# An attention and expert block on eight cores: the second expert layer with tokens on the partitions of its sums

## The chip, the cores and the metric

The kernel runs on the eight cores of one Trainium2 chip, one sequence of the batch on each core. The metric is the device time of the slowest core, in microseconds (us). A core has TensorE (PE in the profile, with its weight loads as PEld), VectorE (DVE), ScalarE (ACT), GpSimd (POOL) and SyncE (SP), which here only issues transfers.

## What is computed

Per core x has 512 tokens of 128 numbers. After two layer norms and a causal attention with 16 heads of 8, whose result is added to x, comes the expert part, on which the change acts:

```
gate = einsum('bsd,de->bse', x, W_gate)
kth  = top_k(gate, 2)[0][..., -1:]
mask = softmax(where(gate >= kth, gate, -inf), axis=-1)
h = relu(einsum('bsd,edh->bseh', x, W1) + b1)
y = einsum('bseh,ehd->bsed', h, W2) + b2
out = x1 + (y * mask[..., None]).mean(axis=-2)
```

Here x is the layer norm of x1, the attention's result. There are 8 experts, and h has 512 numbers for each token and expert. All experts are computed for all tokens; the mask is zero for six of the eight.

## The kernel before, in words

**Stages.** Attention goes through eight stages (half, g): two halves of 256 queries, and four groups of four heads. Each engine runs a list of steps of its own, made by `tensor_plan`, `scalar_plan`, `vector_plan` and `pool_plan`. The order is written out by hand: the tables TENSOR_AT, SCALAR_AT, VECTOR_AT and POOL_AT put a step after stage t and head h, and TENSOR_BY, SCALAR_BY, VECTOR_BY and POOL_BY put one before chunk n of the expert part. Steps that need a bank of PSUM for a short time (WORK_STEPS) take turns over two rings of banks, and each waits until the reader of the step before it in its bank is done.

**Expert part.** Its work is cut into 14 sums (SUMS): experts 0 to 4 for the first 256 tokens, then for the other 256, experts 5 and 6 for all 512, and expert 7 in two halves. Each sum has four chunks of 128 hidden numbers: 56 chunks, 48 of 256 tokens and 8 of 512.
- L1 (lines 1125 to 1127): the first layer of a chunk, three matmuls. The weights are split in a high part (fp32r) and a low part, as are the tokens; w_lo with x_hi, w_hi with x_lo and w_hi with x_hi are added up in a bank of PSUM, with hidden numbers on the partitions and tokens along the bank.
- HID: ScalarE (lines 757 and 761) or VectorE (lines 932 and 936) adds the bias, takes the maximum with 0, and does it twice, once rounded to fp32r (h_hi) and once in fp32 (hr). HID_ON gives VectorE 19 of the 56 chunks.
- HL (line 537): the low part, hr - h_hi, on GpSimd for 42 chunks and on VectorE for 14 (LO_ON).
- L2 (lines 1143, 1144 and 1146): the second layer, nine chunks behind the first (LAG). The stationary operand is a 128x128 block of W2 (w_lo, w_hi, w_hi) and the hidden values move, 256 or 512 columns. The sum of an expert stands in PSUM with the 128 outputs on the partitions and the tokens along the bank.
- CB (lines 951 and 955): VectorE adds b2 (a value per partition), multiplies by the expert's mask and adds the product to y_sum. The mask of a token must here be the same on all partitions, so the masks go from SBUF to memory and come back by a broadcast to 128 partitions (lines 575 to 583, on SP's queue): experts 0 and 1 (junk), then the other six (later_masks, tile p).
- OT (lines 971 and 959): at the end y_sum is turned, 128 tokens at a time, x1 is added, and SP's queue stores it (line 586).

Twelve buffers (RING) hold the hidden values in turn. L1 of chunk n + 10 is placed after L2 of chunk n. The weights come in eight transfers into two raw buffers; ScalarE or VectorE makes the high part and GpSimd the low part (line 644), the last four pieces of them by W_CHUNKS during the expert part. B1T turns b1 and b2, so that they stand on partitions. Other lines that the prediction names: 982 warms TensorE up with the identity at the start, 1102 is the gate (128 columns loaded, 8 moving), and 1091 the output projection (128 loaded, 128 moving, fp32, two records for each call).

The wait that the second layer has for a sum's bank, and its matmuls:

```
if m == 0: pe.wait_ge(exp_ready, NST)
elif m == 1: pe.wait_ge(o_copied, LAST + 1)
else: pe.wait_ge(*sum_read(m - 2))
```

Of the kernel before, what the change touches and what calls it, by code (L numbers as in the profile page):

```python
# [64 lines left out]
LO_ON = ["vector" if n % 4 == 1 else "gpsimd" for n in range(NCH)]  # L65
HID_ON = ["vector" if n < FILL or n % 4 == 3 else "scalar" for n in range(NCH)]
# [32 lines left out]
def slots():  # L99

    at, m = [], HG + LEAD
    for n, heads in enumerate(MX_HEADS):
# [15 lines left out]
VECTOR_AT = {("KP", 1): (0, 2), ("VP", 0): (0, 3), ("QP", 1): (0, 3), ("VP", 1): (1, 2), ("X1", 0, 0): (6, 0),  # L118
# [16 lines left out]
TENSOR_BY = {("NT", 7): 0, ("AT", 1): 2, ("WO", 1): 3, ("X2T", 1): 8, ("GT", 1): 10, ("MKT", 1): 15}  # L135
SCALAR_BY = {("AT", 1): 11, ("X2T", 1): 17, ("GE", 1): 22, ("MKT", 1): 27}
VECTOR_BY = {("NT", 7): 7, ("X1", 1, 0): 12, ("X1", 1, 1): 12, ("X1", 1, 2): 13, ("X1", 1, 3): 13, ("XN2", 1): 14,
             ("X2L", 1): 17, ("GT", 1): 19, ("GE", 1): 20}
# [5 lines left out]
        "scalar", "scalar", "scalar", "scalar"]  # L144

# [24 lines left out]
def tensor_plan():  # L170
# [25 lines left out]
    plan += [("OT", 0), ("OT", 1)]  # L196
# [3 lines left out]
def scalar_plan():  # L200
# [14 lines left out]
    for n in range(FILL + 1, NCH):  # L215
        plan += placed(SCALAR_BY, n)
        if HID_ON[n] == "scalar":
            plan.append(("HID", n))
        plan += split(W_CHUNKS, len(W_HEADS), n, "scalar")
    return by_heads(plan)  # L220


def vector_plan():
# [9 lines left out]
    plan += [("HL", n) for n in range(FILL - 1) if LO_ON[n] == "vector"] + [("NT", LAST - 1)]  # L233
    for n in range(FILL, NCH + LAG + 2):
# [4 lines left out]
        if 0 <= n - 1 < NCH and LO_ON[n - 1] == "vector":  # L239
            plan.append(("HL", n - 1))  # L240
# [3 lines left out]
    plan += [("OT", 0), ("OT", 1)]  # L244
# [3 lines left out]
def pool_plan():  # L248
# [7 lines left out]
    for n in range(NCH):  # L256
        plan += placed(POOL_BY, n)
        if LO_ON[n] == "gpsimd":
# [8 lines left out]
WORK_STEPS = ("B1T", "YT", "KP", "QP", "VP", "KS", "QS", "NMT", "NT", "AT", "WO", "X2T", "GT", "MKT", "OT")  # L267
# [27 lines left out]
def moe_block_kernel(nc, x, ln_w, ln_b, wqkv, wo, w_gate, w1, b1, w2, b2, out):  # L295
# [5 lines left out]
    masks = nc.dram_tensor("masks", [E, S], F32, kind="Internal").ap()  # L301

    with ExitStack() as ctx:
# [26 lines left out]
        b_s = sb("b_s", [E * C + E, P])  # L330
        b_t = sb("b_t", [P, E * C + E])
# [47 lines left out]
        later_masks = p_rows[:, (RING - 4) * S:(RING - 4 + E - 2) * S].rearrange("p (e s) -> p e s", s=S)  # L379
        mb = [junk[:, e, :] for e in range(2)] + [later_masks[:, e, :] for e in range(E - 2)]  # L380
# [14 lines left out]
        b_loaded = sem("b_loaded")  # L395
        consts_loaded = sem("consts_loaded")
# [10 lines left out]
        b_t_ready = sem("b_t_ready")  # L407

# [37 lines left out]
        masks_stored = sem("masks_stored")  # L446
        masks_loaded = [[sem(f"masks_loaded{half}{part}") for part in range(2)] for half in range(2)]
# [4 lines left out]
        h_lo_ready = {engine: sem(f"h_lo_ready_{engine}") for engine in ("gpsimd", "vector")}  # L452
        hidden_ready = {engine: sem(f"hidden_ready_{engine}") for engine in ("scalar", "vector")}
        l2_done = sem("l2_done")
        masked_ready = sem("masked_ready")
        y_ready = sem("y_ready")
        ob_ready = sem("ob_ready")
# [11 lines left out]
        def sum_read(n):  # L469

            n = min(n, len(SUMS) - 1)
            return (y_ready, n + 1) if SUMS[n][0] == 0 else (masked_ready, sum(e > 0 for e, _, _ in SUMS[:n + 1]))
# [8 lines left out]
        def work_read(step):  # L481
# [4 lines left out]
                "YT": (y_t_ready, n + 1),  # L486
                "KP": (kq_lo_ready, 2 * n + 1),
# [10 lines left out]
                "MKT": (m_t_ready, n + 1),  # L498
            }[k]
# [18 lines left out]

        def lo_done(n):
# [667 lines left out]
```

## Time and profile before

| | us |
|---|---|
| median of 3 runs (lowest to highest) | 126.36 (126.19 to 126.78) |
| the profiled execution | 125.36 |
| its span on core 4, first to last instruction | 123.6 |
| spans of the eight cores | 120.2 to 123.6 |

Busy in that span: TensorE 110.0 us in 847 matmuls, its weight loads 91.7 us, VectorE 99.4, ScalarE 79.0, GpSimd 89.8. The chip moved 8.07 MB for the core, 65 GB/s. A line of the trace is named by its line in the kernel, as L1143. A start is given in us from the beginning of the span. Matmuls are pipelined: one that takes 0.28 us can start every 0.12 us, so what a matmul costs is read from the distance of starts. In a timeline the second number is how long the group took from its first start to its last end.

### The profile page before, as it was taken

What the parts mean: (1) busy time and instruction counts of PE and PEld (TensorE: products, weight loads), DVE (VectorE), ACT (ScalarE), POOL (GpSimd) and SP (SyncE); (2) the same over time, 40 slices, a digit from 0 to 9 for tenths busy, and PEclk for the clock granted to TensorE, in tenths of its full rate; (3) what the DMA queues carried; (4) which work ended last, traced back from release to release, by engine and by line L of the source; (5) the groups of instructions that cost most, each with busy time, mean ns of one, the idle gap of its engine ahead of it and who ended that gap; (6) DMA issues with size and microseconds to landing.
All of it is one profiled execution on the core that took longest, in us unless ns stands there. A gap on an engine that the chain in (4) does not pass through costs nothing.

```text
span 123.6 us, 2762 instructions; the slowest of 8 cores (120.2 to 123.6 us)
## 1 busy us (share of the span) xinstructions
PE 110.0 (89%) x847; PEld 91.7 (74%) x847; DVE 99.4 (80%) x299; ACT 79.0 (64%) x186; POOL 89.8 (73%) x115
## 2 busy tenths in 40 slices
PE   4879989999999699999799999889798499999971
PEld 4767779886877457756667889689797488988860
DVE  5596979777999487796887768999991699899981
ACT  2215658866967877687575577795799368976200
POOL 7399939788878566648426825979999599999800
PEclk9999999999999999999999999999999999999998
DMA  2530010134643516150150257000019900000002
GB/s 85 134 129 0 11 35 11 48 102 131 200 123 100 156 38 152 27 166 0 23 152 3 34 104 185 22 0 3 11 33 63 229 14 0 0 5 0 0 0 85
DMA packets 10429, 8.07 MB, mean 65 GB/s; under 512 B 1144, under 2 KB 9392, under 8 KB 10416
## 3 DMA queue, kind: packets, MB, share of 16 engines
q1 hardware_dynamic: 9984, 7.71, 25.3%
q10 hardware_dynamic: 432, 0.20, 0.6%
q8 instruction: 7, 0.11, 0.4%
q14 instruction: 6, 0.05, 0.2%
HBM read 6.84 MB, written 0.28 MB: 58 GB/s over the span
## 4 chain that ended last, share of the span: by engine, by line
PE 65%; DVE 10%; DMA 8%; issue 7%; ACT 6%; SPq 2%; POOL 1%; ACTq 0%
PE pv_ps L1074 8%; PE shared L1032 7%; PE st_ps L1057 6%; PE shared L1125 5%; DMA w_raw<-in_w_dram 5%; PE shared L1127 4%; PE shared L1126 4%; PE pv_ps L1143 3%; PE pv_ps L1146 3%; DMA early<-in_x_dram 3%; PE pv_ps L1144 3%; PE st_ps L1146 2%; PE st_ps L1144 2%; PE st_ps L1143 2%; PE shared L971 2%
## 5 line engine op out<-in xcount | busy, mean ns | idle before, releaser
L844 DVE CUSTOM_DVE_ANT_0 junk<-shared,mask 128x128 f32<-128x128 f32 (+1 forms) x64 | 28.8, 488 | 6.9 <-PE shared L1032 5.1
L719 ACT ACTIVATE p<-st_ps 128x384 f32<-128x384 f32 (+1 forms) x48 | 24.4, 528 | 6.7 <-PE st_ps L1057 6.4
L638 POOL TENSOR_SCALAR_AFFINE_SELECT p<-p 128x256 f32<-128x256 f32 x32 | 13.4, 428 | 12.7 <-ACT p L719 12.6
L644 POOL TENSOR_TENSOR w_lo<-w_raw,w_hi 128x512 fp32r<-128x512 f32 x16 | 20.7, 1295 | 1.8 <-ACT w_hi L731 1.4
L1032 PE MATMUL shared<-kz,q 128*128 128x128 f32 (+1 forms) x64 | 20.4, 369 | 0.7 <-DVE qn L844 0.5
L1057 PE MATMUL st_ps<-q,kz 128*128 128x256 f32 x96 | 19.1, 281 | 0.0
L1057 PEld LDWEIGHTS st_ps<-q,kz 128*128 128x128 f32 x96 | 15.7, 189 | 3.2 <-ACT p L719 1.2
L537 POOL TENSOR_TENSOR kz<-p,kz 128x256 fp32r<-128x256 f32 (+1 forms) x15 | 14.7, 995 | 2.8 <-DVE p L936 2.8
L1125 PE MATMUL shared<-x,w_lo 128*128 128x256 f32 (+1 forms) x44 | 14.0, 318 | 2.1 <-DVE p L936 1.5
L1032 PEld LDWEIGHTS shared<-kz,q 128*128 128x128 f32 x64 | 10.6, 189 | 5.2 <-issue 3.9
L757 ACT ACTIVATE kz<-shared,b_t 128x256 fp32r<-128x256 f32 (+1 forms) x17 | 8.6, 503 | 8.8 <-PE shared L1127 8.8
L1074 PE MATMUL pv_ps<-p,v_op 128*32 128x256 f32 (+1 forms) x192 | 13.0, 354 | 0.4 <-ACT o_sb L726 0.4
L1127 PE MATMUL shared<-x,w_hi 128*128 128x256 f32 (+1 forms) x44 | 13.0, 295 | 0.0
L1126 PE MATMUL shared<-x,w_hi 128*128 128x256 f32 (+1 forms) x44 | 13.0, 294 | 0.0
L537 POOL TENSOR_TENSOR kq<-p,q 128x256 fp32r<-128x256 f32 (+1 forms) x12 | 11.2, 954 | 1.7 <-DVE p L936 1.7
L537 POOL TENSOR_TENSOR kz<-early,kz 128x256 fp32r<-128x256 f32 x15 | 12.3, 841 | 0.0
L1125 PEld LDWEIGHTS shared<-x,w_lo 128*128 128x128 f32 x44 | 8.3, 188 | 3.6 <-DVE p L936 2.3
L955 DVE TENSOR_TENSOR attn<-attn,o_sb 128x256 f32<-128x256 f32 (+1 forms) x12 | 8.7, 727 | 0.4
L761 ACT ACTIVATE p<-shared,b_t 128x256 f32<-128x256 f32 (+1 forms) x17 | 9.0, 531 | 0.0
L1126 PEld LDWEIGHTS shared<-x,w_hi 128*128 128x128 f32 x44 | 8.3, 189 | 0.2
L982 PE MATMUL st_ps<-ident 128*128 128x128 f32 x34 | 7.0, 377 | 1.6 <-POOL ident L598 1.6
L1127 PEld LDWEIGHTS shared<-x,w_hi 128*128 128x128 f32 x44 | 8.3, 188 | 0.2
(143 smaller groups left out, 303.3 us busy)
## 6 DMA issues: line engine op xcount, KB each, us to landing
w_raw<-in_w_dram SPq DMA_DIRECT2D x8, 512.0 KB, 4.5
p<-masks SPq DMA_DIRECT2D x2, 768.0 KB, 9.1
kz<-x SPq DMA_DIRECT2D x24, 32.0 KB, 1.9
junk<-masks SPq DMA_DIRECT2D x2, 256.0 KB, 6.5
early<-in_x_dram SPq DMA_DIRECT2D x2, 128.0 KB, 3.2
out_dram<-xr SPq DMA_DIRECT2D x2, 128.0 KB, 1.9
wqkv_s<-in_wqkv_dram ACTq DMA_DIRECT2D x1, 192.0 KB, 3.1
wo_s<-in_wo_dram SPq DMA_DIRECT2D x1, 64.0 KB, 3.4
```

The lines of the kernel that those rows point to most:

```text
L537: engine.tensor_tensor(h_lo[n % RING][:, 0:tokens], hr[n % RING][:, 0:tokens], h_hi[n % RING][:, 0:tokens].bitcast(F32), ALU.subtract).the ...
L638: g.affine_select(out=v, in_=v, compare_op=ALU.is_ge, fill=0.0, base=0, pattern=[[0, 2], [1, P]], channel_multiplier=-1).then_inc(p_masked, 1)
L644: g.tensor_tensor(w_lo[:, n, part], w_raw[:, at % WRAW, part], w_hi[:, n, part].bitcast(F32), ALU.subtract).then_inc(w_lo_ready, 1)
L719: a.activation(p[:, s % 2, h, 4 * u:4 * u + w // P, :].rearrange("p b q -> p (b q)"), st_ps[:, n % 2, 0:w], ACT.Exp, scale=scale).then_inc ...
L761: a.activation(hr[n % RING][:, 0:tokens], l1_banks[L1_BANK[n]][:, 0:tokens], ACT.Relu, bias=b_t[:, e * C + c:e * C + c + 1]).then_inc(hidd ...
L844: last = v.tensor_tensor_reduce(out=junk[:, n % 2, at:at + w], in0=bank_of(step)[:, at:at + w], in1=mask[:, S - w:S], op0=ALU.add, op1=ALU ...
L1032: last = t.matmul(bank_of(step)[:, at:at + w], q1[:, g, i * P:(i + 1) * P], kz[:, g, h, 0:w], start=True, stop=True)
L1057: last = t.matmul(st_ps[:, n % 2, at:at + tiles * P], kz[:, g, h, j * P:(j + 1) * P], q2[:, s % 2, first:first + tiles * P], start=True, s ...
L1074: last = t.matmul(pv_ps[R * h:R * h + R, s % 2, first:first + tiles * P], v_op[:, j, HG * g + h, :], p[:, s % 2, h, 4 * u + at // P:4 * u ...
L1125: t.matmul(bank, w1_of(w_lo, e, c), x2_hi[:, cols], start=True, stop=False)
L1126: t.matmul(bank, w1_of(w_hi, e, c), x2_lo[:, cols], start=False, stop=False)
L1127: t.matmul(bank, w1_of(w_hi, e, c), x2_hi[:, cols], start=False, stop=True).then_inc(l1_filled, 1)
```

## The change

The second layer changes sides. The hidden values, 128 tokens at a time, are now the stationary operand and a 128x128 block of W2 moves. A sum then has the tokens on the partitions and the 128 outputs along the bank. A unit (m, i, c) is sum m, token tile i and chunk c, three matmuls; the units of a sum go tile by tile, and the four places of its chunks share them evenly. The mask of a token is now one value per partition (m_tok), so CB is one operation for each tile of 128 tokens that adds the product straight to x1. The trip of the masks through memory, y_sum and its transposes are gone, and x1 is stored, tile 3 by ScalarE's queue.

VectorE's chunks no longer add the bias: with max(h + b, 0) = max(h, -b) + b they take max(h, -b), once rounded and once minus the rounded value, both from PSUM. So their low part needs neither hr nor HL. The missing b times W2 does not depend on the token: BC sums it for each expert and half on TensorE, CT turns it and adds b2, and BM multiplies it by the masks and adds it to x1. VectorE now takes 25 chunks, and GpSimd makes the low part of ScalarE's 31.

```diff
-LO_ON = ["vector" if n % 4 == 1 else "gpsimd" for n in range(NCH)]
-HID_ON = ["vector" if n < FILL or n % 4 == 3 else "scalar" for n in range(NCH)]
+HID_ON = ["vector" if n < FILL or n % 8 in (1, 4, 7) else "scalar" for n in range(NCH)]
+def shifted(e, half):
+    return [c for m, (other, first, tokens) in enumerate(SUMS) if other == e and first <= half * HALF < first + tokens
+            for c in range(C) if HID_ON[C * m + c] == "vector"]
...
 TENSOR_AT: + ("BC", 0): (5, 0), ("BC", 1): (6, 0)
 VECTOR_AT: + ("B1T",): (4, 1), ("BC", 0): (5, 0), ("BC", 1): (6, 0)
 TENSOR_BY: + ("BC", 2): 0, ("BC", 3): 38, ("CT",): 43, ("BM", 0): 46, ("BM", 1): 49
 VECTOR_BY: + ("BC", 2): 8, ("BC", 3): 47, ("CT",): 52, ("BM", 0): 57, ("BM", 1): 60
...
-        plan.append(("L2", n))
+        m, part = divmod(n, C)
+        tiles = tiles_of(*SUMS[m][1:])
+        units = [("L2", m, i, c) for i in tiles for c in range(C)]
+        plan += units[part * len(tiles):part * len(tiles) + len(tiles)]
...
-            for half in range(2):
-                sp.wait_ge(m_t_ready, half + 1)
-                sp.dma_start(masks[:, cols], m_t[:, cols]).then_inc(masks_stored, 16)
-                sp.wait_ge(masks_stored, 16 * (half + 1))
-                for part, (first, to) in enumerate(((0, junk), (2, later_masks))):
...
-                    sp.dma_start(to[:, :, cols], source).then_inc(masks_loaded[half][part], 16)
+            for tiles in ((0, 1), (2,)):
+                sp.wait_ge(acc_ready, acc_last(tiles))
+                sp.dma_start(out_t[:, tiles[0]:tiles[-1] + 1, :], x1[:, tiles[0]:tiles[-1] + 1, :]).then_inc(out_stored, 16)
...
+                elif k == "STORE":
+                    act.wait_ge(acc_ready, acc_last((3,)))
+                    act.dma_start(out_t[:, 3, :], x1[:, 3, :]).then_inc(out_stored, 16)
...
                     if n >= RING:
-                        act.wait_ge(l2_done, n - RING + 1)
+                        act.wait_ge(l2_done, l2_ended(n - RING))
...
-                    v.tensor_scalar(h_hi[n % RING][:, 0:tokens], l1_banks[L1_BANK[n]][:, 0:tokens], b_t[:, e * C + c:e * C + c + 1], 0.0,
-                                    ALU.add, ALU.max).then_inc(hidden_ready["vector"], 1)
...
+                    v.tensor_scalar(h_hi[n % RING][:, 0:tokens], l1_banks[L1_BANK[n]][:, 0:tokens], b_neg[:, e * C + c:e * C + c + 1], None,
+                                    ALU.max).then_inc(hidden_ready["vector"], 1)
+                    dve.wait_ge(*hi_done(n))
+                    v.scalar_tensor_tensor(out=h_lo[n % RING][:, 0:tokens], in0=l1_banks[L1_BANK[n]][:, 0:tokens],
+                                           scalar=b_neg[:, e * C + c:e * C + c + 1], in1=h_hi[n % RING][:, 0:tokens].bitcast(F32),
+                                           op0=ALU.max, op1=ALU.subtract).then_inc(hidden_ready["vector"], 1)
...
-                    v.scalar_tensor_tensor(out=whole[:, cols], in0=sum_banks[n % 2][:, 0:tokens], scalar=b_t[:, E * C + e:E * C + e + 1],
-                                           in1=mb[e][:, cols], op0=ALU.add, op1=ALU.mult).then_inc(y_ready if e == 0 else masked_ready, 1)
-                    if e > 0:
-                        dve.wait_ge(*sum_read(n))
-                        v.tensor_tensor(y_sum[:, cols], y_sum[:, cols], masked[:, cols], ALU.add).then_inc(y_ready, 1)
+                    for i in tiles_of(first, tokens):
+                        if acc_before(step, (i,)) > 0:
+                            dve.wait_ge(acc_ready, acc_before(step, (i,)))
+                        v.scalar_tensor_tensor(out=x1[:, i, :], in0=sum_banks[n % 2][:, i * P - first:i * P - first + P],
+                                               scalar=m_tok[:, i, e:e + 1], in1=x1[:, i, :], op0=ALU.mult, op1=ALU.add).then_inc(acc_ready, 1)
...
+            def constants(bank, n):
+                for e in range(2 * n, 2 * n + 2):
+                    for half in range(2):
+                        at = 4 * half + 2 * (e % 2)
+                        for c in shifted(e, half):
+                            first, final = c == shifted(e, half)[0], c == shifted(e, half)[-1]
+                            t.matmul(bank[:, at:at + 2], w2_of(w_lo, e, c), b_parts[:, e * C + c, :], start=first, stop=False)
+                            last = t.matmul(bank[:, at:at + 2], w2_of(w_hi, e, c), b_parts[:, e * C + c, :], start=False, stop=final)
...
-                    t.matmul(bank, w2_of(w_lo, e, c), h, start=(c == 0), stop=False)
-                    t.matmul(bank, w2_of(w_hi, e, c), h, start=False, stop=False)
+                    t.matmul(bank, h_hi[n % RING][:, cols], w2_of(w_lo, e, c), start=(c == 0), stop=False)
+                    t.matmul(bank, h_hi[n % RING][:, cols], w2_of(w_hi, e, c), start=False, stop=False)
                     pe.wait_ge(*lo_done(n))
-                    t.matmul(bank, w2_of(w_hi, e, c), l, start=False, stop=(c == C - 1)).then_inc(l2_done, 1)
-                elif k == "OT":
...
+                    t.matmul(bank, h_lo[n % RING][:, cols], w2_of(w_hi, e, c), start=False, stop=(c == C - 1)).then_inc(l2_done, 1)
+                elif k == "CT":
+                    for half in range(2):
+                        last = t.transpose(bank[0:E, half * D:(half + 1) * D], b_sum[:, half, :], ident[:, :])
+                elif k == "BM":
+                    for i in range(2):
+                        at = half * HALF + i * P
+                        last = t.matmul(bank[:, i * P:(i + 1) * P], m_t[:, at:at + P], b2_rows[:, half, :], start=True, stop=True)
```

## Rows read from the trace of the kernel before

**Rows 1.** Spans of the cores and their mean granted TensorE clock.
```profile
core 4: 123.6 us, clock 0.997
```
**Rows 2.** The page: busy time, share of the span, instructions.
```profile
PE 110.0 (89%) x847; PEld 91.7 (74%) x847; DVE 99.4 (80%) x299; ACT 79.0 (64%) x186; POOL 89.8 (73%) x115
```
**Rows 3.** Stretches: from, to, length; busy us of each engine, clock, DMA share, GB/s.
```profile
69.20:80.00 10.80, 9.96 (x84) 9.39 (x81) 8.51 (x22) 7.93 (x22) 6.52 (x10) 1.00 0.45 99
80.00:98.00 18.00, 14.79 (x121) 13.94 (x120) 14.15 (x34) 13.72 (x36) 15.84 (x18) 1.00 0.34 43
98.00:119.35 21.35, 21.35 (x136) 19.18 (x136) 20.25 (x31) 12.92 (x26) 18.52 (x17) 1.00 0.05 15
```
**Rows 4.** The same view of a stretch of the attention stages.
```profile
58.00:62.00 4.00, 3.10 (x29) 2.55 (x28) 2.85 (x10) 2.38 (x8) 2.05 (x3) 1.00 0.13 32
```
**Rows 5.** Waits from 69 to 118 us: us in total, times, longest.
```profile
PE pv_ps L1143 <- DVE attn L951: 2.0, 1, 2.0
PE shared L1125 <- DVE p L936: 1.5, 3, 0.7
```
**Rows 6.** The chain of waits around 95 us: start, us, what.
```profile
95.05 1.79 issue
...
97.38 0.38 PE pv_ps L1143
```
**Rows 7.** DMA issues: KB each, median us to landing.
```profile
p<-masks SPq DMA_DIRECT2D x2, 768.0 KB, 9.1
```
**Rows 8.** Timeline of TensorE at the second layer's end: start, us.
```profile
115.43 0.40 PE L1146 MATMUL pv_ps<-kq,w_hi 128*128 128x512 f32 x1
...
116.36 0.28 PE L1143 MATMUL st_ps<-kz,w_lo 128*128 128x256 f32 x1
...
119.07 0.28 PE L1146 MATMUL pv_ps<-kz,w_hi 128*128 128x256 f32 x1
```
**Rows 9.** Timeline of the weight loads, at three places.
```profile
59.08 0.52 PEld L1102 LDWEIGHTS shared<-wg_s,x_t 128*128 128x128 f32 x4 [0.54 <-issue]
...
73.34 0.52 PEld L1091 LDWEIGHTS shared<-wo_s,a_t 128*128 128x128 f32 x4
...
119.24 0.20 PEld L971 LDWEIGHTS shared<-ident,attn 128*128 128x128 f32 x2
```
**Rows 10.** Groups of weight loads: busy us, mean ns, idle before.
```profile
L1127 PEld LDWEIGHTS shared<-x,w_hi 128*128 128x128 f32 x44 | 8.3, 188 | 0.2
```
**Rows 11.** Timeline of TensorE at 74 us.
```profile
74.01 0.29 PE L1144 MATMUL st_ps<-kz,w_hi 128*128 128x256 f32 x1
...
74.27 0.28 PE L1125 MATMUL st_ps<-x,w_lo 128*128 128x256 f32 x1
```
**Rows 12.** Groups of VectorE by shape: busy us, mean ns, idle before.
```profile
L537 DVE TENSOR_TENSOR kz<-early,kz 128x256 fp32r<-128x256 f32 x5 | 5.7, 1140 | 0.0
...
L951 DVE SCALAR_TENSOR_TENSOR o_sb<-pv_ps,b_t,p 128x256 f32<-128x256 f32 x4 | 1.9, 474 | 0.3 <-PE pv_ps L1146 0.3
...
L951 DVE SCALAR_TENSOR_TENSOR o_sb<-pv_ps,b_t,p 128x512 f32<-128x512 f32 x1 | 0.8, 751 | 0.1
```
**Rows 13.** The chain of waits at the end: start, us, what.
```profile
119.39 0.50 DVE o_sb L951
...
119.91 0.44 DVE attn L955
120.34 0.14 issue
120.48 0.42 PE shared L971 x2
...
120.93 0.42 DVE xr L959
```
**Rows 14.** Weight loads of the first microseconds, and the stretch 3 to 4 us.
```profile
2.60 2.89 PEld L982 LDWEIGHTS st_ps<-ident 128*128 128x128 f32 x13
...
3.00:4.00 1.00, 1.00 (x7) 1.00 (x6) 0.05 (x1) 0.89 (x2) 0.31 (x1) 1.00 0.95 243
```

More of the change, by code:

```diff
@@ L144, with tiles_of @@
         "scalar", "scalar", "scalar", "scalar"]
+def tiles_of(first, tokens):
+    return range(first // P, (first + tokens) // P)
 def placed(table, at):
@@ L265, with acc_before, acc_last, acc_after @@
 PE_PLAN = tensor_plan()
-WORK_STEPS = ("B1T", "YT", "KP", "QP", "VP", "KS", "QS", "NMT", "NT", "AT", "WO", "X2T", "GT", "MKT", "OT")
+ACC_OPS = []
+for _step in vector_plan():
+    if _step[0] == "CB":
+        ACC_OPS += [(_step, (i,)) for i in tiles_of(*SUMS[_step[1]][1:])]
+    elif _step[0] == "BM":
+        ACC_OPS.append((_step, tuple(tiles_of(_step[1] * HALF, HALF))))
+def acc_before(step, tiles):
+    at = ACC_OPS.index((step, tiles))
+    return max([n + 1 for n in range(at) if set(ACC_OPS[n][1]) & set(tiles)], default=0)
+def acc_last(tiles):
+    return max(n + 1 for n, op in enumerate(ACC_OPS) if set(op[1]) & set(tiles))
+def acc_after(step):
+    return max(n + 1 for n, op in enumerate(ACC_OPS) if op[0] == step)
+WORK_STEPS = ("B1T", "BC", "CT", "YT", "KP", "QP", "VP", "KS", "QS", "NMT", "NT", "AT", "WO", "X2T", "GT", "MKT", "BM")
 WORK_AT = {s: n for n, s in enumerate(s for s in PE_PLAN if s[0] in WORK_STEPS)}
@@ L469, in sum_read @@
         def sum_read(n):
-            n = min(n, len(SUMS) - 1)
-            return (y_ready, n + 1) if SUMS[n][0] == 0 else (masked_ready, sum(e > 0 for e, _, _ in SUMS[:n + 1]))
+            return acc_ready, acc_after(("CB", n))
         def bank_of(step):
@@ L498, in work_read @@
                 "MKT": (m_t_ready, n + 1),
+                "BM": (acc_ready, acc_after(step)) if k == "BM" else None,
             }[k]
@@ L517, in split_of, with l2_count, l2_ended @@
             return 2 * SPLIT_ORDER.index(n) + 2
+        def l2_count(m, i, c):
+            e, first, tokens = SUMS[m]
+            return C * (sum(len(tiles_of(*before[1:])) for before in SUMS[:m]) + i - first // P) + c + 1
+        def l2_ended(n):
+            m, c = divmod(n, C)
+            return l2_count(m, tiles_of(*SUMS[m][1:])[-1], c)
         def lo_done(n):
-            return h_lo_ready[LO_ON[n]], LO_ON[:n + 1].count(LO_ON[n])
+            return (h_lo_ready, HID_ON[:n + 1].count("scalar")) if HID_ON[n] == "scalar" else hidden_done(n)
         def hi_done(n):
@@ L570, in _ @@
                                  w2_t[:, e:e + 2, :, :]).then_inc(w_loaded[n], 16)
[L571 to L587 removed]
+            for tiles in ((0, 1), (2,)):
+                sp.wait_ge(acc_ready, acc_last(tiles))
+                sp.dma_start(out_t[:, tiles[0]:tiles[-1] + 1, :], x1[:, tiles[0]:tiles[-1] + 1, :]).then_inc(out_stored, 16)
+            sp.wait_ge(out_stored, 48)
         @block.gpsimd
@@ L930, in one @@
                     if n >= RING:
[L931 to L939 removed]
+                        dve.wait_ge(l2_done, l2_ended(n - RING))
@@ L983, in one @@
                 elif k == "B1T":
-                    rows = E * C + E
-                    pe.wait_ge(b_loaded, 32)
+                    rows = E * C
+                    pe.wait_ge(b_loaded, 16)
                     t.transpose(bank[:, 0:rows], b_s[:, :], ident[0:rows, 0:rows]).then_inc(work_filled, 1)
@@ L1128, in one @@
                 elif k == "L2":
-                    n = step[1]
-                    m, e, c, first, tokens = CHUNKS[n]
-                    bank = sum_banks[m % 2][:, 0:tokens]
-                    if c == 0:
+                    m, i, c = step[1:]
+                    n = C * m + c
+                    e, first, tokens = SUMS[m]
+                    cols = slice(i * P - first, i * P - first + P)
+                    bank = sum_banks[m % 2][:, cols]
+                    if c == 0 and i == first // P:
                         if m == 0:
```

119 lines of the change are left out of this document (62 added, 57 removed), and 2 rows, old and new, of the table TENSOR_AT.

## The prediction, as put on record

> **What bounds the kernel now.** I read the cores first. The profile is of core 4, one of the two slowest, with a span of 123.6 us [rows 1]. The sum below is made against that profiled execution: span 123.6 us, time 125.36 us. The median of the three runs, 126.36 us, is 1.0 us above it, and I add that at the end.
>
> The page says that TensorE is busy 89% of the span, with exactly as many weight loads as matmuls, 847 of each [rows 2]. That one-to-one count is the row this case turns on. The stretches then say where TensorE is the limit. In the 21.35 us from 98.00 it is busy for every one of them. From 80 to 98 it idles 3.21 us and from 69.2 to 80 it idles 0.84 us. The granted clock is 1.00 in all of these [rows 3]. In the attention stages TensorE is nearly full too, its largest gap 0.90 us between 58 and 62 [rows 4]. The waits name the idle time in the expert stage: 2.0 us is one wait of L1143 for VectorE's L951, and 1.5 us are three waits of L1125 for VectorE's second half of a chunk (L936) [rows 5]. The chain shows the first one. At 95.05 there are 1.79 us of "issue", then L951, then L1143 at 97.38 [rows 6]. L951 is the first product that needs a mask of expert 2 or later, and its masks come by the 768 KB broadcast that takes 9.1 us to land [rows 7]. So the expert stage is TensorE's own work plus about 4 us of waits.
>
> **Step 1, what a matmul costs by its shape.** Near the end, TensorE runs second-layer matmuls with nothing between them. From 115.43 to 116.36 four matmuls with 512 columns moving start 0.93 / 4 = 0.233 us apart. From 116.36 to 119.07 there are 23 intervals with 256 columns moving: 2.71 / 23 = 0.118 us. Over the whole stage I take 0.117 and 0.232 [rows 8]. Next, what a load costs when little moves behind it. The four loads of L1102, whose matmuls move 8 columns, take 0.52 us together and 0.19 us one by one, so they start (0.52 - 0.19) / 3 = 0.110 us apart. The four of L1091, which move 128 columns, give the same [rows 9]. A 128x128 load is thus hidden under 256 moving columns, and sets the pace under 128.
>
> **Step 2, the second layer.** Today its 56 chunks are 48 of 256 tokens and 8 of 512, three matmuls each: 144 x 0.117 + 24 x 0.232 = 22.4 us. Afterwards the hidden values are the stationary side, which holds 128 tokens, and the weights move with 128 columns. That makes 48 x 2 + 8 x 4 = 128 units of three matmuls, 384 matmuls and 384 loads. At 0.111 us they take 42.6 us. **Plus 20.2 us.** The arithmetic is the same; half of each load no longer has work above it. Two of the three matmuls of a unit use the same stationary operand, but so do L1126 and L1127 today, and the second of them still shows a load of 0.19 us for each of its 44 matmuls [rows 10], so I count all 384. The bounds: 0.110 below, and above 0.130, the pace of two second-layer matmuls of 256 columns where several waits stand between them, (74.27 - 74.01) / 2 [rows 11], since each unit carries waits of its own. That is 19.8 to 27.5 us; the value taken is that of L1091, the same shape.
> The Trainium skill gives another pace (TensorE: Matmul & The Clock Gate, Back-to-back issue gap): a sustained stream of load and matmul with 128 columns runs at about 81 ns each. By it the second layer would take 31.1 us, plus 8.7 instead of plus 20.2; the rows show 0.110 for this shape, and they decide.
>
> **Step 3, the constant rows.** For each expert and half, every chunk that VectorE takes adds two matmuls with a 128x128 load and two moving columns. By the new list (n below 6, or n mod 8 in 1, 4, 7) that is 10, 6, 5 and 7 chunks for the four steps, 28 in all, so 56 matmuls. They are like L1102's: 56 x 0.111 = **plus 6.2 us**, of which 32 matmuls (3.6 us) lie in stages 5 and 6 and 24 in the expert stage. The only cover in the attention stages is the idle time of [rows 4], a wait on a chain of small steps; I credit 0.5 us of it, and bound the cover by 0 and 1.1. The two transposes of the sums cost 0.2 us. The product of masks and constant rows is four 128-column matmuls, in fp32, which the trace issues as two each (L1091: four records for two calls): 8 x 0.111 = 0.9 us. **Plus 1.1 us** together. The new reductions and additions on VectorE lie under TensorE's work.
>
> **Step 4, the other engines.** VectorE loses its 14 low parts (five of them take 5.7 us) and gains six more chunks of two operations on 256 columns of PSUM, which cost 0.474 us each by the row of L951, 5.7 us [rows 12]. Its mask products (L951, 0.474 us for 256 columns and 0.751 for 512) and their additions become 32 products of 128 columns. From 0.474 and 0.751 the slope gives 0.34 us for 128, 11 us in all, less than the two kinds cost now. GpSimd loses 11 of 42 low parts, ScalarE six chunks. All three get lighter while TensorE's stage gets longer, so none of this reaches the end, neither as gain nor as loss. What it costs if that cover goes is at most the waits of step 5. ScalarE's and VectorE's chunks now wait for the last unit of the chunk whose buffer they reuse. With tile-major order that is up to two slots later; behind them are queued only further chunks, produced ten slots ahead, so I cost it at nothing.
>
> **Step 5, the waits.** With masks as one value per partition, the stores, the broadcasts and their wait are gone: minus 2.0 us of idle time. The other waits came from VectorE being behind TensorE by less than 1 us each time. TensorE now spends 6 x 0.111 - 3 x 0.117 = 0.3 us more on a 256-token chunk, 4.7 us by the fifteenth, so VectorE is no longer late. I take away all the idle time of [rows 3], these 2.0 us among it: 0.84 + 3.21 = **minus 4.0 us**; the bounds are 2 and 5. What is late next is TensorE itself.
>
> **Step 6, the tail.** From the last second-layer matmul's end at 119.35 the chain is product 0.50, sum 0.44, issue 0.14, two transposes 0.42 and an addition 0.42: 2.0 us, and then 2.2 us to the end, the store [rows 13]. Afterwards two products of 128 columns follow, 2 x 0.34 plus 0.1, and the same 2.2 us. **Minus 1.2 us**; the bounds are 0.5 and 1.6, since the last two stores now come from two queues.
>
> **Sum.** 20.2 + 6.2 + 1.1 - 0.5 - 4.0 - 1.2 = +21.8 us. The profiled execution becomes 147.2 us and the median 148.2 us: slower by 17%.
>
> **Rivals.**
> *Stream-bound, faster.* If loads of hidden tiles were fully hidden, the pace would be that of the moving columns. The only loads that close together are those of the transposes, 0.20 - 0.14 = 0.06 us apart [rows 9]. Then the second layer takes 384 x 0.06 = 23.0 us (+0.6), the constants 3.4, the rest 0.7, and 0.6 + 3.4 + 0.7 - 0.5 - 4.0 - 1.2 = -1.0 us: 125.4 us. It comes out ahead once the pace is below 0.062 us. Against it: those loads are 0.14 us long, every other 128x128 load is 0.19 us, and loads of 0.19 us never start closer than 0.11. Chance 0.04.
> *Half-hidden loads.* If a part of each load overlapped, the pace would lie between, (0.111 + 0.06) / 2 = 0.085: minus 10.0 on the second layer and 1.5 on the constants, 136.7 us. No row shows it. Chance 0.05. The section of the Trainium skill's page on TensorE that is named in step 2 would have about this come out, 135.0 us with its 81 ns.
> *A repeated operand is loaded once.* The change would then not be the doubling that it looks like: per unit two paces of a load and one of moving columns, 2 x 0.111 + 0.06 = 0.282 us, 128 x 0.282 = 36.1 us, 141.7 us. Only [rows 10] speak, and against. Chance 0.03.
> *TensorE at half speed.* Early in the trace thirteen loads of the same shape take 2.89 us, 0.22 us each, though the record of the granted clock says 1.00 (2.4 GHz) there [rows 14]. In the long stage that would be 384 x 0.11 = 42 us more, above 185 us. Against it: from 10 us on no stretch of the trace shows that pace, busy or not. Chance 0.02.
>
> **How the numbers follow.** My case gets 0.85, and 0.01 of no change beside it. Its own bounds are 148.2 - 0.4 - 1.0 - 0.6 - 0.4 = 145.8 at the bottom and 148.2 + 7.3 + 2.0 + 0.5 + 0.7 = 158.7 at the top, if all went one way. The top is nearly all the pace, and the row behind it stands apart from the many at 0.118; at a pace of 0.12 (3.5 more) and the waits kept (2.0) it is 153.7. I give 141.5 to 154.0 us: down to the repeated-operand case, leaving out the other three rivals and the far end of the pace. No change means within 0.5%, about what a measurement of this kernel can tell. Faster comes from the first rival alone: 0.04. Slower is my case and the other three rivals: 0.85 + 0.05 + 0.03 + 0.02 = 0.95.
>
> **What would show it.** About 390 matmuls and loads on the second layer's lines, loads still 0.19 us long, starts 0.11 us apart. TensorE without idle time from 70 us on, its load row as full as its matmul row, the last second-layer matmul near 142 us. No wait for a mask. VectorE and GpSimd with gaps in the expert stage, waiting for TensorE. The tail after the last matmul at 3.0 us. I am wrong if the loads start closer than 0.10 us, if the load count is well below the matmul count, or if TensorE idles over 3 us in the expert stage.

## The result, and the profile after

The changed kernel takes 167.55 us, the median of four runs (166.64 to 167.84); the kernel before took 126.28 us on the same chip (124.88 to 126.78). The ratio is 1.332 with an interval of 1.311 to 1.352; this ratio and those below compare only executions in the faster of the chip's two states, so they differ a little from the quotients of the medians. The direction was as forecast, the size was not: 148.2 us was predicted, with a range that ended at 154.0. The profiled execution took 167.63 us.

The page of the slowest core, core 4: its span and spread, the two rows of TensorE with their counts, and the granted clock in 40 slices.

```profile
span 165.9 us, 3361 instructions; the slowest of 8 cores (143.6 to 165.9 us)
...
PE 155.5 (94%) x1125; PEld 138.5 (83%) x1125; DVE 92.3 (56%) x310; ACT 75.7 (46%) x175; POOL 77.3 (47%) x104
...
PEclk9999999999968999999999999999975555555555
```

The last line holds the answer: from the 31st slice on, the clock is at 5 and stays there. The row of before never showed this. All cores of the same execution, with span and mean granted clock:

```profile
core 0: 144.2 us, clock 0.997
core 1: 144.8 us, clock 0.997
core 2: 152.3 us, clock 0.945
core 3: 146.2 us, clock 0.973
core 4: 165.9 us, clock 0.858
core 5: 145.1 us, clock 0.988
core 6: 143.6 us, clock 0.997
core 7: 145.0 us, clock 0.997
```

Seven cores run the same instructions in 143.6 to 152.3 us, and the metric is the eighth. Over the four runs, 8 of 32 core executions took 163.1 to 166.1 us, at a clock of 0.844 to 0.867, one to three cores in each run and not the same ones. The other 24 took 143.4 to 152.3 us.

**A core that keeps its clock.** Core 0, in stretches (from, to, length, busy us and count of PE, PEld, DVE, ACT, POOL, clock, DMA share, GB/s):

```profile
69.00:80.00 11.00, 11.00 (x115) 10.16 (x114) 6.40 (x22) 5.61 (x14) 1.25 (x2) 1.00 0.01 1
80.00:98.00 18.00, 16.96 (x150) 16.77 (x149) 12.22 (x32) 10.29 (x27) 12.83 (x17) 1.00 0.00 1
98.00:119.40 21.40, 21.40 (x167) 20.34 (x166) 8.94 (x20) 11.70 (x23) 13.24 (x14) 1.00 0.01 2
119.40:141.60 22.20, 22.14 (x190) 21.52 (x190) 8.93 (x25) 4.20 (x10) 3.67 (x5) 1.00 0.03 7
```

Against [rows 3]: TensorE is full, its weight-load row is now as full as its matmul row, and VectorE, ScalarE and GpSimd have thinned out. The end of its chain of waits (start, us, what):

```profile
140.20 0.11 PE pv_ps L1208
140.31 0.11 PE pv_ps L1209
140.43 0.11 PE pv_ps L1211
...
141.43 0.13 PE pv_ps L1211
141.56 0.03 issue
141.58 0.35 DVE x L1003
141.94 0.26 DVEq L338
```

Matmuls with 128 moving columns start 0.11 us apart, and 2.64 us remain after the last one. The groups of weight loads on the same core (count, then busy us and mean ns of one):

```profile
L1209 PEld LDWEIGHTS st_ps<-w_hi,kz 128*128 128x128 f32 x48 | 9.2, 192 | 0.0
L1211 PEld LDWEIGHTS st_ps<-w_hi,kz 128*128 128x128 f32 x48 | 9.2, 192 | 0.0
```

L1209 uses the same stationary operand as the L1208 just ahead of it and has a load of 0.19 us all the same.

**The core that loses it.** The same view of stretches on core 4, around the fall:

```profile
115.00:118.90 3.90, 3.90 (x28) 3.55 (x27) 2.02 (x4) 2.34 (x4) 2.57 (x2) 1.00 0.01 4
118.90:122.30 3.40, 3.40 (x29) 3.22 (x28) 0.28 (x2) 1.47 (x3) 2.55 (x2) 1.00 0.00 0
122.30:125.70 3.40, 3.40 (x19) 3.40 (x18) 1.39 (x3) 0.84 (x2) 0.73 (x1) 0.51 0.00 0
125.70:160.00 34.30, 34.30 (x157) 33.36 (x158) 7.46 (x21) 3.36 (x8) 2.90 (x4) 0.50 0.01 3
```

And TensorE's timeline there (start, length of one, line, out<-in, shape):

```profile
120.13 0.39 PE L1191 MATMUL shared<-x,w_hi 128*128 128x512 f32 x1
120.36 0.17 PE L1034 MATMUL shared<-b_parts,w_lo 128*128 128x2 f32 x1
...
121.73 0.25 PE L1035 MATMUL shared<-b_parts,w_hi 128*128 128x2 f32 x1
...
122.32 0.37 PE L1209 MATMUL pv_ps<-w_hi,kz 128*128 128x128 f32 x1
...
122.71 0.52 PE L1189 MATMUL shared<-x,w_lo 128*128 128x256 f32 x1
```

At 122.3 the granted clock goes from 1.00 (2.4 GHz) to 0.50 (1.2 GHz). TensorE was not idle before it: it was busy for all of the 3.40 us in the second row. Its last work of another kind was the row of 14 constant matmuls of experts 6 and 7 (L1034, L1035, the step BC 3), each a 128x128 load behind which two columns move; between that row and the fall lie 0.5 us with four second-layer matmuls. Afterwards it is busy for all of 34.3 us and the clock stays at 0.50. The end of this core's chain:

```profile
162.18 0.21 PE pv_ps L1209
162.39 0.21 PE pv_ps L1211
```

The account: from 122.3 to its last second-layer matmul at 163.3, core 4 takes 41.0 us. Core 0 takes 21.9 us for the same part of the program (119.7 to 141.6). That is 19.1 us. Core 4 is also 2.6 us late when it comes there; it has one other short fall, at 47.3 us. 144.2 + 19.1 + 2.6 = 165.9 us.

### The profile page after: what moved, and what is told of

It reads as the page before. It is cut to its first block, busy times and chain, and to the rows that moved or that the text cites. A ratio compares the mean times of both kernels' runs of the same rounds, so it can differ in the third digit from the quotient of the medians.

```text
span 165.9 us, 3361 instructions; the slowest of 8 cores (143.6 to 165.9 us)
## 1 busy us (share of the span) xinstructions
PE 155.5 (94%) x1125; PEld 138.5 (83%) x1125; DVE 92.3 (56%) x310; ACT 75.7 (46%) x175; POOL 77.3 (47%) x104
## 4 chain that ended last, share of the span: by engine, by line
PE 83%; DMA 5%; DVE 4%; SPq 3%; ACT 2%; issue 2%; POOL 1%; DVEq 0%
PE shared L1096 6%; PE pv_ps L1138 6%; PE pv_ps L1211 6%; PE pv_ps L1209 6%; PE st_ps L1209 6%; PE st_ps L1211 6%; PE shared L1189 6%; PE pv_ps L1208 5%; PE st_ps L1121 5%; PE st_ps L1208 5%; PE shared L1191 4%; PE shared L1190 4%; SPq L610 3%; DMA w_raw<-in_w_dram 3%; DMA early<-in_x_dram 2%; PE shared L1035 2%
## 5 line engine op out<-in xcount | busy, mean ns | idle before, releaser
L1096 PE MATMUL shared<-kz,q 128*128 128x128 f32 (+1 forms) x64 | 21.0, 379 | 1.1 <-DVE qn L885 0.8
L1189 PE MATMUL shared<-x,w_lo 128*128 128x256 f32 (+1 forms) x44 | 16.5, 374 | 1.4 <-DVE kq L976 1.0
L1209 PE MATMUL st_ps<-w_hi,kz 128*128 128x128 f32 x48 | 16.6, 345 | 0.0
L1211 PE MATMUL st_ps<-w_hi,kz 128*128 128x128 f32 x48 | 16.5, 345 | 0.0
L586 POOL TENSOR_TENSOR kz<-p,kz 128x256 fp32r<-128x256 f32 (+1 forms) x11 | 9.8, 899 | 14.4 <-ACT p L802 14.3
L1208 PE MATMUL st_ps<-w_lo,kz 128*128 128x128 f32 x48 | 16.0, 333 | 0.0
L973 DVE TENSOR_SCALAR kz<-shared,b_neg 128x256 fp32r<-128x256 f32 x15 | 7.2, 479 | 13.2 <-PE shared L1191 12.9
L586 POOL TENSOR_TENSOR kz<-early,kz 128x256 fp32r<-128x256 f32 x10 | 7.3, 734 | 14.1 <-ACT early L802 14.1
L1191 PE MATMUL shared<-x,w_hi 128*128 128x256 f32 (+1 forms) x44 | 13.9, 315 | 0.0
L1190 PE MATMUL shared<-x,w_hi 128*128 128x256 f32 (+1 forms) x44 | 13.8, 314 | 0.0
L1208 PEld LDWEIGHTS st_ps<-w_lo,kz 128*128 128x128 f32 x48 | 12.5, 261 | 0.3 <-issue 0.2
L1211 PEld LDWEIGHTS st_ps<-w_hi,kz 128*128 128x128 f32 x48 | 12.6, 263 | 0.0
L1209 PEld LDWEIGHTS st_ps<-w_hi,kz 128*128 128x128 f32 x48 | 12.6, 262 | 0.0
```

What stands on the lines that cost most here:

```text
L1096: last = t.matmul(bank_of(step)[:, at:at + w], q1[:, g, i * P:(i + 1) * P], kz[:, g, h, 0:w], start=True, stop=True)
L1189: t.matmul(bank, w1_of(w_lo, e, c), x2_hi[:, cols], start=True, stop=False)
L1190: t.matmul(bank, w1_of(w_hi, e, c), x2_lo[:, cols], start=False, stop=False)
L1191: t.matmul(bank, w1_of(w_hi, e, c), x2_hi[:, cols], start=False, stop=True).then_inc(l1_filled, 1)
L1208: t.matmul(bank, h_hi[n % RING][:, cols], w2_of(w_lo, e, c), start=(c == 0), stop=False)
L1209: t.matmul(bank, h_hi[n % RING][:, cols], w2_of(w_hi, e, c), start=False, stop=False)
```

## The experiments

Two questions: what takes the clock, and whether the terms of the sum are right where the clock stays. Experiments 1 to 4 leave out or replace terms of the result, so their outputs are other numbers and only their times are used. What is said of a core's clock over time comes from one profiled execution of eight cores for each kernel; of the other executions the span and the mean clock of each core are known.

**1. Without the last row of constants** (changed kernel as the base):
```diff
-TENSOR_BY = {..., ("BC", 3): 38, ("CT",): 43, ("BM", 0): 46, ("BM", 1): 49}
+TENSOR_BY = {..., ("CT",): 43, ("BM", 0): 46, ("BM", 1): 49}
+                    v.memset(b_sum[:, :, 6:8], 0.0)
```


> Leaves out the 14 matmuls with two moving columns that sum the constants of experts 6 and 7 before chunk 38; all else stays. In the changed kernel they end at 122.0 us on core 4 and its granted clock reads 0.5 from 122.34 to the end, in one to three of eight cores per run. Theory A (these matmuls in a row are what the clock falls after, and the second layer's 128-column matmuls don't bring it back): no core with a long stretch at 0.5, slowest core 143 to 146 us, time 145 to 148. Theory B (the second layer's 128-column matmuls alone bring the clock down, the constants are a coincidence): one to three cores at 163 to 166 us as before, or some cores falling elsewhere in the stage, time 155 to 168.


Measured: 150.28 us (148.83 to 155.43, 5 runs; before 127.31 on that chip), ratio 1.192 (1.171 to 1.213). That is 2 us above the 145 to 148 of theory A and well below theory B. In the profiled run, spans of 142.7 to 147.1 us, the slowest of 40 core executions 153.2 us, and no fall near 122 us on any core. The 14 matmuls cost 1.5 us themselves (144.2 on core 0 there, 142.7 on the two cores at 1.000 here), but the metric moved by 17.3. Three cores did fall later, though, with second-layer matmuls still to do, 7 to 8 us before their end. Two stretches of core 0, the fall inside the second:

```profile
125.20:136.00 10.80, 10.80 (x93) 10.44 (x93) 4.52 (x14) 2.03 (x5) 2.19 (x3) 1.00 0.01 2
136.00:146.00 10.00, 7.32 (x46) 7.01 (x45) 1.94 (x7) 0.00 (x0) 0.00 (x0) 0.64 0.09 26
```

**2. Without any constants:**
```diff
-TENSOR_AT = {..., ("BC", 0): (5, 0), ("BC", 1): (6, 0), ...}    # and BC 2, BC 3 of TENSOR_BY, VectorE's too
+                    v.memset(b_sum[:, :, :], 0.0).then_inc(b_sum_ready, 1)
```


> Leaves out all 56 matmuls of the constants (28 pairs). By step 3 of the prediction, 56 x 0.111 = 6.2 us go on a core whose clock stays: undisturbed cores at 138 to 139 us instead of 144 to 145. Theory A: neither the short falls at 43 to 50 us nor the long one, time 139 to 142. Theory B: short falls may go, the long one stays, time 155 to 165. If the matmuls in stages 5 and 6 had cover, the undisturbed cores are at 140 to 142.


Measured: 147.17 us (145.79 to 147.97, 5 runs), ratio 1.165 (1.144 to 1.186). That is 5 us above theory A's 139 to 142. The four cores at 1.000 took 138.0 to 140.1 us (median 138.5), those of the changed kernel at 0.997 took 143.6 to 145.0 (median 144.5): about 6 us for the 56 matmuls, as step 3 said. A fall remained on one core, core 7, from 131.0 us to the end (145.4 us in all):

```profile
127.70:131.00 3.30, 3.30 (x29) 3.18 (x29) 1.30 (x3) 0.00 (x0) 0.00 (x0) 1.00 0.00 0
131.00:142.70 11.70, 11.70 (x54) 11.24 (x53) 2.16 (x7) 0.00 (x0) 0.00 (x0) 0.50 0.04 11
```

All 29 matmuls of the first line move 128 columns. So a full TensorE with nothing but such matmuls lost the clock too, with no row of two-column matmuls in the whole kernel.

The short falls that four cores of the changed kernel have between 46 and 51 us are gone as well. Just ahead of them that kernel has its longest row of constants, 20 matmuls of two columns among attention work. Core 4 of the changed kernel, whose row runs from 44.5 to 46.6 us:

```profile
44.00:47.20 3.20, 3.20 (x27) 2.94 (x26) 1.83 (x9) 1.43 (x4) 2.16 (x3) 1.00 0.01 3
47.20:50.70 3.50, 3.50 (x22) 2.28 (x24) 1.99 (x7) 1.66 (x4) 0.57 (x2) 0.51 0.51 152
```

Over all profiled executions, six kernels have this row, and 27 of their 48 cores fell from 1.00 between 45 and 51 us, from 0.7 us ahead of the row's end to 1.9 us behind it. The four kernels without it (before, and experiments 2, 7 and 8) had no such fall on 32 cores; two of these fell near 43.5 us, behind idle time of TensorE. With the wider matmuls of attention behind the row the clock was back by 54 us on all 27.

**3. The same 14 matmuls, 256 columns moving instead of two:**
```diff
-   t.matmul(bank[:, at:at + 2], w2_of(w_lo, e, c), b_parts[:, e * C + c, :], ...)
+   t.matmul(bank[:, 0:2 * P], w2_of(w_lo, e, c), w_hi[:, E // 2 + e // 2, col:col + 2 * P], ...)   # n == 3 only
```


> The 14 matmuls before chunk 38 keep their number, place and weight loads, but move 256 columns instead of 2 (so the constants of experts 6 and 7 are other numbers). Theory A in its form 'few moving columns': no long stretch at 0.5, slowest core 144 to 146.5 us, time 146 to 149. Rival A2 (any extra load work there, or the step's waits, brings the clock down): one to three cores at 163 to 166 us again, time 166 to 168.


Measured: 153.2 us (151.87 to 153.69, 4 runs, no interval), spans of 144.3 to 151.3 us. Equally many loads and matmuls at the same place, and no core of the profiled run fell between 66 and 142 us; none of 32 core executions took over 151.9 us. Core 4, right behind the row:

```profile
119.00:122.40 3.40, 3.40 (x32) 3.40 (x31) 2.29 (x5) 0.84 (x2) 0.94 (x2) 1.00 0.00 0
```

So the long fall hangs on how little moves in this row, not on its loads alone nor on its place. The time is still 4 us above the 146 to 149 expected: the two cores at 151 us had been at 0.50 for 10.2 us from 44 us on.

**4. The second layer with 256 columns moving** (the stationary side is as in the changed kernel; bank and weights are widened on both):
```diff
-   t.matmul(bank, h_hi[n % RING][:, cols], w2_of(w_lo, e, c), ...)
+   t.matmul(bank, h_hi[n % RING][:, cols], w2w_lo, ...)          # 2 * P columns; three times
```


> Every second-layer matmul keeps its 128-column load but moves 256 columns of W2 instead of 128 (so the sums hold other numbers); the constants stay as they are. If a load costs 0.111 and 256 columns 0.117 us, TensorE's work grows by only 384 x 0.006 = 2.3 us: undisturbed cores at 146 to 147 us. Theory A: the clock may still fall after the constants at 122 us, but comes back within one reading of the record (3.4 us), so no core is over 150 us and the time is 148 to 151. Theory B: no fall at all in the expert stage, same time. Theory C (the stage's length or heat of all cores, not the columns): long falls stay, time 168 or more. If the pace were set by moved columns and not by loads, undisturbed cores would rise to over 160 us.


Measured: 151.62 us (150.77 to 153.5, 4 runs), ratio 1.201 (1.178 to 1.223), just above the 148 to 151 expected. Twice the arithmetic in 384 matmuls, and it is faster than the changed kernel by about 16 us. Its own timeline (core 3) shows why the arithmetic is nearly free:

```profile
139.80 0.28 PE L1212 MATMUL st_ps<-w_hi,kz 128*128 128x256 f32 x1
...
141.45 0.28 PE L1211 MATMUL pv_ps<-w_lo,kz 128*128 128x256 f32 x1
```

Fourteen intervals in 1.65 us: 0.118 us for 256 columns, against 0.112 for 128. Cores at full clock took 145.4 to 146.9 us, only 1.2 to 2.7 over 144.2. The second layer is bound by loads, as step 2 said. And the row of 14 is unchanged here, yet no core fell in the expert stage of the profiled run, and none of 32 core executions took over 151.7 us. The long fall from 122 us needs both: the row of two-column matmuls, and the 128-column stream after and around it.

**5. The same 14 matmuls, spread.** One pair ahead of each of seven chunks, 38 to 44; the work is that of the changed kernel, with the steps that need the result placed later:
```diff
-TENSOR_BY = {..., ("BC", 3): 38, ("CT",): 43, ("BM", 0): 46, ("BM", 1): 49}
+TENSOR_BY = {..., ("BP", 0): 38, ("BP", 1): 39, ..., ("BP", 5): 43, ("BC", 3): 44, ("CT",): 47, ("BM", 0): 50, ("BM", 1): 52}
```


> The changed kernel with the same work in another order: the seven pairs of constant matmuls for experts 6 and 7, in a row before chunk 38 so far (1.55 us), stand one pair each before chunks 38 to 44, between first-layer matmuls of 256 columns and second-layer ones; the steps that need their result follow later. Theory A1 (the clock falls after the row of them, that is after work of one kind without moving columns in between): no fall at 120 to 124 us, cores at 143 to 148 us as in the run without these matmuls plus 1.5 us, time 149 to 153. Theory A2 (what counts is the share of moving columns over the whole stretch from chunk 38 on, and the pairs lower it wherever they stand): in some cores a long fall still comes between 120 and 135 us, slowest cores 155 to 166, time 158 to 168.


Measured: 154.28 us (151.38 to 157.72, 6 runs; before 127.37), ratio 1.192 (1.184 to 1.201), the slowest of 48 core executions 155.8 us; 1 us above the range of theory A1, and below A2. Nothing is left out, and about 13 us are gone. Core 0 at the place of the row, and at its end:

```profile
121.40:124.80 3.40, 3.40 (x26) 3.13 (x25) 1.32 (x4) 2.42 (x4) 2.09 (x2) 1.00 0.00 0
...
128.20:137.00 8.80, 8.80 (x81) 8.80 (x79) 2.10 (x7) 3.35 (x8) 2.22 (x3) 1.00 0.01 2
137.00:152.00 15.00, 12.66 (x89) 12.07 (x88) 4.57 (x13) 0.00 (x0) 0.73 (x1) 0.77 0.07 19
```

The clock stays at the place of the row. It falls when the first-layer matmuls with 256 and 512 columns have ended and the rest is 128-column units: all eight cores fell at 138.8 to 145.0 us and stayed down to their ends, 3 to 10 us later; on two of them (5 and 6) the second layer was within 0.7 us of its end. Experiment 1 had the same late fall. This order of the constants does not touch that part; another order of the two layers was not tried.

**6. The constants alone, on the kernel before.** Its second layer and masks, with VectorE's chunks as max(h, -b) and the 56 constant matmuls:
```diff
-HID_ON = ["vector" if n < FILL or n % 4 == 3 else "scalar" for n in range(NCH)]
+HID_ON = ["vector" if n < FILL or n % 8 in (1, 4, 7) else "scalar" for n in range(NCH)]
...
+   h_hi = max(l1, b_neg);  h_lo = max(l1, b_neg) - h_hi          # VectorE's chunks, both from PSUM
+   ("BC", 0..3) as in the changed kernel; L951 takes b_sum in place of b_t
```


> The kernel before with the other half of the change alone: VectorE takes 25 chunks as max(h, -b) with the low part from PSUM and the 56 matmuls of the constants; the second layer keeps its weights as the stationary side with 256 or 512 columns moving, the masks keep their trip. By the terms of the prediction: plus 6.2 for the constants, minus 0.5 for cover, minus up to 2 for the waits that VectorE and GpSimd cause (the mask's wait of 2 us stays): time 129 to 132 us. Theory A on the clock: it may fall after the constants before chunk 38, as there, but the second layer's wider matmuls bring it back within 3.4 us, so no core is over 135 us. If instead it stays at 0.5 to the end, one or more cores are at 135 to 145 us, and the second layer's shape is not what keeps it down.


Measured: 137.19 us (136.62 to 137.44, 6 runs; before 125.72), ratio 1.095 (1.088 to 1.101). Expected were 129 to 132, so this missed by 5 us. The spans went from 127.1 to 135.6 us. Again the clock. Seven of the eight cores fell at the row of 20 at 45 us (see experiment 2), and six fell in the expert stage too, in another manner (core 3, stretches):

```profile
89.70:93.10 3.40, 1.01 (x9) 0.91 (x9) 2.94 (x11) 1.23 (x4) 1.61 (x3) 1.00 0.01 2
93.10:96.50 3.40, 3.40 (x19) 3.40 (x18) 2.51 (x6) 1.67 (x5) 0.94 (x2) 0.50 0.02 5
96.50:99.90 3.40, 3.40 (x31) 3.40 (x30) 2.19 (x5) 3.17 (x9) 3.40 (x4) 0.99 0.01 2
...
103.40:106.80 3.40, 1.09 (x9) 0.89 (x8) 1.29 (x4) 1.16 (x3) 2.52 (x3) 1.00 0.97 150
106.80:110.20 3.40, 3.40 (x15) 3.11 (x14) 1.85 (x5) 0.84 (x2) 0.74 (x1) 0.50 0.30 108
110.20:113.60 3.40, 3.40 (x22) 3.02 (x21) 2.15 (x4) 2.45 (x5) 1.31 (x1) 1.00 0.02 5
```

Here each fall follows a stretch in which TensorE was busy for 1.0 to 1.1 of 3.4 us, with one wait of 2.4 us for VectorE's chunk and one of 2.3 for the product that waits for its mask, and with 256-column matmuls behind it the clock is back in the next stretch. The row of 14 stands at chunk 38 in this kernel too, and no core fell behind it. The Trainium skill (TensorE: Matmul & The Clock Gate, Why this matters for your kernels) asks that TensorE have no idle gaps between bursts lest its clock drop; these two falls go that way, and the long fall of the changed kernel, after 3.40 busy us of 3.40, is one that such care does not prevent.

**7. The turned second layer alone, on the kernel before.** Hidden values and low parts as before, no constants; tiles, sums, mask columns and stores as in the changed kernel:
```diff
-   t.matmul(bank, w2_of(w_lo, e, c), h, ...)                     # 256 or 512 tokens move
+   t.matmul(bank, h_hi[n % RING][:, cols], w2_of(w_lo, e, c), ...)   # 128 weight columns move
```


> The flipped second layer alone: VectorE's and ScalarE's chunks, the low parts and their engines as in the kernel before, no constants (only b2 times the masks is added at the end). By the terms: plus 20.2, plus 1.1, minus 4.0, minus 1.2 on a core whose clock stays, so undisturbed cores at 138 to 140 us against 120 to 124 before. If VectorE's and GpSimd's relief mattered to the end, they are at 141 us or more, above those of the run without constants (138.0 to 138.6). Clock: no fall at 122 us; some cores fall in the last 10 to 16 us, when only second-layer matmuls are left; time 142 to 150 us.


Measured: 143.27 us (141.59 to 145.32, 4 runs; before 125.72; no interval), as expected; cores near full clock took 136.5 to 138.5 us, up to 1.5 under the 138 to 140 expected. No core of the profiled run fell while TensorE had second-layer work. Core 1, the stretch in which before had its waits:

```profile
80.00:98.00 18.00, 18.00 (x161) 17.96 (x159) 10.43 (x34) 13.03 (x33) 13.55 (x18) 1.00 0.01 2
```

No idle time at all, on any of the eight cores, although VectorE and GpSimd have their old chunks and low parts. The change's relief of these two engines bought nothing, as step 4 had it; the changed kernel even idles 1.04 us here.

**8. The mask transfer.** The one wait of 2.0 us [rows 5, 6] was read in the prediction as one for the 768 KB broadcast. Behind the idle time is L951 with expert 0, whose mask (junk) comes by the 256 KB broadcast of the second half, issued just ahead of the 768 KB one:

```profile
L951 DVE SCALAR_TENSOR_TENSOR attn<-pv_ps,b_t,junk x1: 483/483/483, 96.8 to 96.8; 128x256 f32<-128x256 f32 x1
```

So, on the kernel before, the large one is held until the small one has landed:
```diff
                 for part, (first, to) in enumerate(((0, junk), (2, later_masks))):
+                    if half == 1 and part == 1:
+                        sp.wait_ge(masks_loaded[1][0], 16)
```


> The kernel before with one wait more on SP's queue: the broadcast of 768 KB for the second half is issued only when that of 256 KB (experts 0 and 1, second half) has landed. In the trace of before the 256 KB go out at 89.49, share the engines with the 768 KB from 89.89 on and land at 96.8, and VectorE's product for expert 0, second half, waits 3.5 us for them, TensorE 2.0 us behind it. If the sharing is what makes them late, they land by 93 to 94 us, the wait is gone, cores at 121 to 122 instead of 123 to 124, time 1 to 2 us less than before (ratio 0.985 to 0.992). If the later masks then come too late for expert 2 of the second half (about 101 us), the wait moves there and nothing is gained.


Measured: 126.35 us (124.47 to 133.22, 12 runs; before 125.72 of 17), ratio 1.001 (0.996 to 1.006); 1 to 2 us less were expected. On core 1 the small transfer landed 4.5 us after its issue instead of 7.3, and over the eight cores 3.6 to 5.5 us instead of 3.5 to 7.3. TensorE's wait behind it, 0.6 to 2.2 us on six cores of before, shrank to 0.2 on one, but the time did not move. TensorE's waits (idle us, times, longest) and stretches on core 1:

```profile
PE shared L1127 <- DVE p L938: 3.0, 5, 0.8
```

```profile
80.00:98.00 18.00, 16.63 (x133) 15.80 (x133) 16.84 (x38) 14.64 (x38) 16.73 (x20) 1.00 0.24 41
98.00:119.35 21.35, 19.35 (x118) 16.53 (x116) 18.55 (x28) 11.50 (x24) 17.46 (x16) 1.00 0.09 17
```

The idle time of 80 to 98 became 1.4 us, from 3.4 on the same core of before (3.21 on core 4, [rows 3]). The next stretch, which had none, now has 2.0: 1.3 ahead of 116.5 us, the rest at the layer's end, which comes earlier here. VectorE's chunks are late next: TensorE waited 1.6 us for them on this core of before and waits 3.0 here (L938 is what L936 is in [rows 5]). So most of what the mask gave back was lost to VectorE; removing its wait alone was worth nothing that the metric shows.

## Why the prediction was wrong

**The step that failed** is the last rival, TensorE at half speed, and the sum's silent premise that all eight cores keep 1.00. The rival was given 0.02 because "from 10 us on no stretch of the trace shows that pace, busy or not". That was true of a program whose long stage moves 256 or 512 columns behind each load; the change takes just this away, so the trace of before could not vouch for it. The rival's own price was too high too: it set the whole second layer at half speed (above 185 us), where the fall came at 122 us, with about 140 of the 384 matmuls left, and cost 19.1 us. Its evidence was no reading either: on core 4 of before the trace's first entry of the granted clock is at 10.3 us, so the 1.00 of [rows 14] stands for a stretch without an entry. And it was no all-or-none case: a quarter of the core executions fell, but the metric is the slowest of eight, and each run had at least one.

**Steps 1 and 2, right on cores at full clock.** 0.112 us a matmul (141.43 - 140.20 = 1.23 us for 11 intervals), 0.213 on core 4 at half clock, where a load lasts 0.33 us instead of 0.19. All 1125 matmuls have a load of their own; nothing was loaded once, half-hidden or stream-bound, and experiment 4 shows the load as the bound. So three of the four rivals are out.

**Step 3, right.** Experiment 2 gives about 6 us for the 56 matmuls; the cover credited (0.5) is smaller than the spread of the cores. What it missed is that 14 of them stand in one row at chunk 38, and 20 in one at 45 us, and what such rows do to the clock.

**Step 4, right.** Experiment 7 keeps the old load on VectorE and GpSimd and has no idle time of TensorE for it.

**Step 5, mis-sized by 1.** All 4.05 us of idle time were credited; core 0 keeps 1.04 us between 80 and 98, nearly all in one wait of L1189 for VectorE's L976. The mask was also put down to the wrong transfer and the wrong expert, and its wait was no gain by itself (experiment 8). That the idle time went because TensorE became slower than VectorE agrees with experiments 7 and 8, but no run tests it alone.

**Step 6, nearly.** 4.2 us of tail became 2.6; forecast was 3.0.

**The sum.** The four cores near full clock (0, 1, 6, 7) took 21.2 to 23.1 us more than before, against 21.8 forecast; that core 0 shows exactly 21.8 (122.4 to 144.2) is luck, as the misses of steps 5 and 6 (+1.0 and -0.4) are smaller than the spread between cores. With the 1.7 us between span and time this would be 146 to 147 us. But even cores without the long fall reached 152.3 us by short ones, at 43 to 54 us and in the last 10 us, so that without the fall at 122 us the metric would be about 152 to 154 (experiment 1 with the 1.5 us of its missing matmuls, 3 and 5). The forecast would have been low by 4 to 6 us even then.

**What stays open.** Why one core falls behind the row of 14 and its neighbour, with the same instructions, does not. Experiments 1, 3, 4 and 5 show which work the long fall needs, not what decides it on a given core. Either kind of work was also seen to go ahead of a fall without the other: the row of 20 at 45 us, among wider matmuls, and the 128-column matmuls of experiment 2. At 122 us they come together, and how much each gives there is not told apart.

## What to carry to other kernels

Count stationary loads, not only arithmetic: behind a 128x128 load, 256 moving columns took 0.118 us here and 128 took 0.112, so a product turned so that 128 move takes nearly twice as long. Experiment 7 shows it with equal arithmetic: 17.6 us more, net of the idle time that it took away. Full rows of TensorE in a profile do not vouch for its clock once the matmuls change shape; where a change shortens what moves behind each load over a long stage, give half speed on one core a real chance, and price the slowest core, not the typical one. Small matmuls that must be issued are better spread among wide ones than put in a row: the same work, spread, was 13 us faster.

## What the runs showed of the hardware

- The granted clock fell from 1.00 to 0.50 on a TensorE that was busy 3.40 us of 3.40, 0.5 us behind 14 matmuls with two moving columns, and stayed at 0.50 through 41 us of full busy time with matmuls that mostly move 128.
- At the end of a row of 20 such matmuls at 45 us, 27 of 48 cores fell from 1.00; on 32 cores without that row none did.
- With 256-column matmuls behind a fall, it came back within one stretch (experiment 6: 0.50, then 0.99). The 24 matmuls of 256 columns of the first layer that still lay among the 128-column units behind 122.3 us on core 4 did not bring it back.
- It also fell with no such row just ahead, in the last 3 to 14 us of experiments 1, 2 and 5, where the matmuls left move 128 columns. On the eight cores each of experiments 3 and 7 it did not fall before the second layer's end.
- At 1.2 GHz the same load-bound matmuls start 0.213 us apart, against 0.112 at 2.4 GHz, and a load lasts 0.33 us against 0.19: the load slows with the clock.
- 256 moving columns cost 0.118 us behind a load, 128 cost 0.112.
